# Causal attention unrolled over its groups: score maxima taken two banks at a time, diagonal blocks masked on GpSimd, probabilities times V issued for two steps together

### Which function is being tuned?

```python
# x: (4, 2048, 256), 16 heads of 16, float32
q, k, v = heads(x @ Wq.T + bq), heads(x @ Wk.T + bk), heads(x @ Wv.T + bv)
att = einsum('bhqd,bhkd->bhqk', q, k) / sqrt(256)
att = softmax(where(tril, att, -inf))
y = einsum('bhqk,bhkd->bhqd', att, v)            # heads joined again
x = layernorm(x + y @ Wo.T + bo)
# then per row: x_q = round(x * 127 / max|x|) as int8, x_q @ weight_q.T, scales, bias
x = layernorm(x + quantized_ffn(x))
```

### What was edited?

The search for maxima is cut into pieces of two banks (1,024 columns), and the ring becomes two slots of two banks. Whole blocks of two heads are one VectorE reduction. On the diagonal a query tile's keys are divided: the 128x128 blocks on the diagonal itself are matmuls of their own, four to a bank; ScalarE copies two banks of them to memory, GpSimd masks that copy, and VectorE reduces it some pieces later. The keys below the diagonal go in pieces "under" and "mid", reduced from the banks. The splitting of the maxima into three parts moves from VectorE to GpSimd. All 16 groups are written out. Probabilities times V is issued in every second step, for the steps three and two behind. The last group keeps three score banks, where it had six.

```diff
-MAXT = [(c, h, i, kc) for c in range(NC) for h in range(HG) for i in range(TPC) for kc in range(c + 1)]
-NMAX = len(MAXT)
-MAX_END = [max(t for t, m in enumerate(MAXT) if m[0] == cc) for cc in range(NC)]
 STILES = HG * NSTEP
-assert RING == PS_RING and STILES % PS_RING == 1
-assert NSTEP % PSLOTS == 0
+assert PSLOTS == 4 and all(f % 2 == 0 for f in FIRST)
+
+
+
+
+
+
+
+TILES = (0, 2, 3, 1)
+ROW = [TILES.index(i) for i in range(TPC)]
+
+
+def chunk_pieces(c):
+
+    order = [("diag", c, hp) for hp in range(2)] + [("under", c, hp) for hp in range(2)] + [("mid", c)]
+    return order + [("full", c, hp, i, kc) for hp in range(2) for i in range(TPC) for kc in range(c)]
+
+
+PIECES = [m for c in range(NC) for m in chunk_pieces(c)]
...
+def attention_entries(g):
+
+
+    search = pieces_of(g + 1) if g + 1 < GROUPS else []
+    slots = spread([1] * len(search), [width(s)[1] for s in range(NSTEP)]) if search else [[]] * NSTEP
+    steps = [[search[e] for e in slot] for slot in slots]
+    if g + 1 == GROUPS:
+        steps[2].append(("rows", g, NC - 1))
+    if g:
+        steps[3].append(("out", g - 1, NC - 1))
     for c in range(NC - 1):
-        if not g.last:
-            steps[MAX_STEP[c] + 4].append(("rows", g.after(1), c))
-        steps[LAST[c] + LAG + 4].append(("out", g, c))
+        steps[LAST[c] + 4].append(("out", g, c))
     return steps
...
+        ring_ps = [banks[:, PS_RING + 1 + 2 * b:PS_RING + 3 + 2 * b, :] for b in range(2)]
...
+        def product(ps, g, c, h, i, kc, keys):
+
+            return nc.tensor.matmul(ps, q_stack[:KS, g % RING, c, h, i * P:(i + 1) * P],
+                                    k_stack[:KS, g % RING, kc, h, keys], start=True, stop=True)
+
+        def fill_piece(ps, g, m):
+
+            kind, c = PIECES[m][:2]
+            if kind == "diag":
+                for b in range(2):
+                    for r, i in enumerate(TILES):
+                        last = product(ps[:, b, r * P:(r + 1) * P], g, c, 2 * PIECES[m][2] + b, i, c,
+                                       slice(i * P, (i + 1) * P))
+            elif kind == "under":
+                for b in range(2):
+                    h = 2 * PIECES[m][2] + b
+                    product(ps[:, b, 0:3 * P], g, c, h, 3, c, slice(0, 3 * P))
+                    last = product(ps[:, b, 3 * P:CH], g, c, h, 1, c, slice(0, P))
+            elif kind == "mid":
+                for h in range(HG):
+                    last = product(ps[:, h // 2, (h % 2) * 2 * P:(h % 2 + 1) * 2 * P], g, c, h, 2, c, slice(0, 2 * P))
+            else:
+                hp, i, kc = PIECES[m][2:]
+                for b in range(2):
+                    last = product(ps[:, b, :], g, c, 2 * hp + b, i, kc, slice(0, CH))
+            return last
...
-        def take_max(dve, g, t):
-
-            c, h, i, kc = MAXT[t]
-            bank = entry_bank("scores", g, t)
-            slot, ps = max_part[c][:, h * TPC + i, kc:kc + 1], ring_ps[bank]
-            keys = (i + 1) * P
-            dve.wait_ge(ring_filled, entry_number("scores", g, t) + 1)
-            if kc < c:
-                last = nc.vector.reduce_max(slot, ps, AX_X)
-            else:
-                dve.nop(nofuse=True)
-                last = nc.vector.tensor_tensor_reduce(
-                    out=masked_tile[:, bank, 0:keys], in0=ps[:, 0:keys], in1=causal[:, CH - keys:],
-                    scale=1.0, scalar=LOWEST, op0=ALU.add, op1=ALU.max, accum_out=slot)
-            last.then_inc(ring_taken, 1)
...
+            if kind != "diag":
+                dve.wait_ge(ring_filled, ENTRY[("piece", g, m)] + 1)
+            if kind == "under":
+                heads = slice(2 * piece[2], 2 * piece[2] + 2)
+                flat = part[:].rearrange("p h r w -> p h (r w)")
+                nc.vector.tensor_reduce(flat[:, heads, 3 * (c + 5) - 3:3 * (c + 5) + 1],
+                                        ps.rearrange("p b (r k) -> p b r k", k=P), AX_X, ALU.max
+                                        ).then_inc(ring_taken[slot], 1)
+            elif kind == "mid":
+                nc.vector.tensor_reduce(part[:, :, ROW[2], c + 2], ps.rearrange("p b (r k) -> p (b r) k", k=2 * P),
+                                        AX_X, ALU.max).then_inc(ring_taken[slot], 1)
+            elif kind == "full":
+                hp, i, kc = piece[2:]
+                nc.vector.tensor_reduce(part[:, 2 * hp:2 * hp + 2, ROW[i], 1 + kc], ps, AX_X, ALU.max
+                                        ).then_inc(ring_taken[slot], 1)
+            for (cc, hp), at in DIAG_AT.items():
+                if m == at + REDUCE_LATER:
+                    reduce_diag(dve, g, cc, hp)
+            for cc in range(NC - 1):
+                if m == PIECE_END[cc] + REDUCE_LATER:
+                    collect_max(dve, g, cc)
+            if g and m == REDUCE_LATER:
+                collect_max(dve, g - 1, NC - 1)
...
+        def reduce_diag(dve, g, c, hp):
+
+            d = diag_number(g, c, hp)
+            dve.wait_ge(diag_masked, d + 1)
+            nc.vector.tensor_reduce(max_part[c][:, 2 * hp:2 * hp + 2, :, 1 + c], diag_tile[:, d % 2], AX_X, ALU.max
+                                    ).then_inc(diag_reduced, 1)
+
+        def collect_max(dve, g, c):
+
+            k = NC * g + c
+            if k:
+                dve.wait_ge(max_split_ready, k)
+            if c == NC - 1:
+                last = slot_of(("piece", g, NPIECE - 1))
+                dve.wait_ge(ring_taken[last[0]], last[1])
+            dve.wait_ge(diag_reduced, diag_number(g, c, 1) + 1)
+            nc.vector.tensor_reduce(neg_max[:, :, 2:4], max_part[c][:, :, 1:3, :], AX_X, ALU.max, negate=True)
+            nc.vector.tensor_reduce(neg_max[:, :, 0:2], max_part[c][:, :, 0:4:3, :], AX_X, ALU.max, negate=True
+                                    ).then_inc(max_collected, 1)
...
+            d = diag_number(g, *PIECES[m][1:])
+            slot, turn = slot_of(entry)
+            act.wait_ge(ring_filled, ENTRY[entry] + 1)
+            if d > 1:
+                act.wait_ge(diag_reduced, d - 1)
+            nc.scalar.activation(diag_tile[:, d % 2].rearrange("p b r k -> p b (r k)"), ring_ps[slot], ACT.Copy
+                                 ).then_inc(ring_taken[slot], 1)
+
+        def mask_diag(pool, g, c, hp):
+
+            d = diag_number(g, c, hp)
+            slot, turn = slot_of(("piece", g, DIAG_AT[(c, hp)]))
+            tile = diag_tile[:, d % 2].rearrange("p b r k -> p (b r) k")
+            pool.wait_ge(ring_taken[slot], turn)
+            nc.gpsimd.affine_select(out=tile, in_=tile, compare_op=ALU.is_ge, fill=LOWEST, base=0,
+                                    pattern=[[0, 2 * TPC], [-1, P]], channel_multiplier=1).then_inc(diag_masked, 1)
+
+        def split_max(pool, g, c):
+
+            k = NC * g + c
+            split, negated = max_split[:, c % 2], neg_max[:].rearrange("p h i -> p (h i)")
+            pool.wait_ge(max_collected, k + 1)
+            if k > 1:
+                pool.wait_ge(ring_filled, ENTRY[("rows", *divmod(k - 2, NC))] + 1)
+            nc.gpsimd.tensor_copy(split[:, 0], negated).then_inc(split_chain, 1)
+            pool.wait_ge(split_chain, (SPLIT_LINKS - 1) * k + 1)
+            nc.gpsimd.tensor_tensor(out=max_rest[:], in0=negated, in1=split[:, 0], op=ALU.subtract
+                                    ).then_inc(split_chain, 1)
+            pool.wait_ge(split_chain, (SPLIT_LINKS - 1) * k + 2)
+            nc.gpsimd.tensor_copy(split[:, 1], max_rest[:]).then_inc(split_chain, 1)
+            pool.wait_ge(split_chain, (SPLIT_LINKS - 1) * k + 3)
+            nc.gpsimd.tensor_tensor(out=split[:, 2], in0=max_rest[:], in1=split[:, 1], op=ALU.subtract
+                                    ).then_inc(max_split_ready, 1)
...
-        def each_group(eng, group):
-
-            group(Group(0, 0))
-            turns = (GROUPS - 2) // RING
-            with eng.Fori(0, turns) as it:
-                for k in range(1, RING + 1):
-                    group(Group(it, k))
-            for n in range(turns * RING + 1, GROUPS):
-                group(Group(0, n))
...
+                for g in range(GROUPS):
+                    for s, step in enumerate(attention_entries(g)):
                         for h in range(HG):
                             scores(g, s, h)
-                            for entry in step[(len(step) * h + HG - 1) // HG:(len(step) * (h + 1) + HG - 1) // HG]:
-                                fill(pe, *entry)
-                            if behind and h == place:
-                                times_v(*behind)
-
-                each_group(pe, group)
-                final = Group(0, GROUPS - 1)
-                for s in range(NSTEP - LAG, NSTEP):
-                    times_v(final, s)
-                fill(pe, "out", final, NC - 1)
+                            for entry in beside(step, h):
+                                fill(pe, entry)
+                            if s % 2 and h == 1:
```

(177 more changed lines are left out.)

207 lines of the change are left out of this document (102 added, 105 removed).

### What does the profiler show before the change?

One profiled execution on the slowest core, in us unless ns is written; L12 is line 12 of the kernel. 1 busy time (PEld: TensorE's weight loads), 2 busy tenths in 40 slices (PEclk: granted clock), 3 DMA queues, 4 the chain that ended last, 5 costly groups with the idle time before them and its releaser, 6 DMA issues. The chain is left out here.

```text
span 2145.9 us, 44266 instructions
## 1 busy us (share of the span) xinstructions
PE 1971.5 (92%) x11988; PEld 799.2 (37%) x11988; DVE 1717.8 (80%) x4621; ACT 1445.3 (67%) x3048; POOL 362.6 (17%) x381
## 2 busy tenths in 40 slices
PE   8585699999999999999999999999999999997774
PEld 5343343333333333333333333333333333325663
DVE  3284589888989798989888888888888888704997
ACT  4332247777777677777777777677777777795776
POOL 5221120101010101010101010101010101114664
PEclk9897899999999999999999999999999999999996
DMA  6987950162524253443435261617070700013432
GB/s 210 192 225 197 188 196 8 15 77 25 68 33 60 32 62 39 57 45 47 49 45 55 38 66 27 65 29 82 11 83 10 88 4 10 7 48 91 146 119 78
DMA packets 177690, 157.08 MB, mean 73 GB/s; under 512 B 44656, under 2 KB 160880, under 8 KB 177456
## 3 DMA queue, kind: packets, MB, share of 16 engines
q1 hardware_dynamic: 176640, 153.65, 41.3%
q10 hardware_dynamic: 816, 0.59, 0.1%
HBM read 94.70 MB, written 59.51 MB: 72 GB/s over the span
## 5 line engine op out<-in xcount | busy, mean ns | idle before, releaser
L882 ACT ACTIVATE probs<-banks 128x512 f32<-128x512 f32 (+3 forms) x2560 | 1185.4, 543 | 421.3 <-PE banks L832 416.4
L412 DVE TENSOR_REDUCE max_part<-banks 128x1 f32<-128x512 f32 x1536 | 1004.3, 684 | 102.1 <-PE banks L389 93.9
L832 PE MATMUL banks<-q_stack,k_stack 99*128 99x512 bf16 (+3 forms) x2560 | 842.6, 352 | 17.2 <-issue 8.5
L389 PE MATMUL banks<-k_stack,q_stack 96*128 96x512 bf16 (+3 forms) x2560 | 808.2, 350 | 26.7 <-DMA k_stack<-k_parts 25.0
L415 DVE CUSTOM_DVE_ANT_0 masked_tile<-banks,causal 128x128 f32<-128x128 f32 (+3 forms) x1024 | 484.1, 483 | 162.2 <-PE banks L389 159.7
L849 PE MATMUL banks<-probs,v_group 128*32 128x512 f32 (+3 forms) x5120 | 601.4, 542 | 5.1 <-ACT probs L882 2.9
L832 PEld LDWEIGHTS banks<-q_stack,k_stack 99*128 99x128 bf16 x2560 | 239.9, 97 | 664.0 <-ACT probs L882 481.4
L810 POOL TENSOR_SCALAR_AFFINE_SELECT probs<-probs 128x512 f32<-128x512 f32 x256 | 162.8, 636 | 1469.9 <-ACT probs L882 1469.9
L389 PEld LDWEIGHTS banks<-k_stack,q_stack 96*128 96x128 bf16 x2560 | 251.6, 98 | 227.8 <-DMA k_stack<-k_parts 25.9
L849 PEld LDWEIGHTS banks<-probs,v_group 128*32 128x32 f32 x5120 | 101.4, 108 | 207.9 <-issue 103.9
L598 PE MATMUL banks<-xT,wT 128*128 128x512 f32 x256 | 123.3, 609 | 0.8 <-DVE wT L702 0.8
(11 more groups left out here) (72 smaller groups left out, 982.4 us busy)
## 6 DMA issues: line engine op xcount, KB each, us to landing
q_stack<-q_parts SPq DMA_DIRECT2D x96, 256.0 KB, 15.1
k_stack<-k_parts SPq DMA_DIRECT2D x96, 256.0 KB, 16.7
x_in<-in_L_attn_x SPq DMA_DIRECT2D x32, 512.0 KB, 4.9
v_scratch<-v_pad SPq DMA_DIRECT2D x16, 1024.0 KB, 5.8
v_group<-v_scratch SPq DMA_DIRECT2D x16, 1024.0 KB, 24.2
q_parts<-parts SPq DMA_DIRECT2D x32, 384.0 KB, 5.0
k_parts<-parts SPq DMA_DIRECT2D x32, 384.0 KB, 2.4
y_scratch<-y_stage SPq DMA_DIRECT2D x64, 128.0 KB, 2.0
```

The lines of the kernel that those rows point to most:

```text
L389: last = nc.tensor.matmul(ps[:, 0:cols], q_stack[:KS, g.slot, c, h, i * P:(i + 1) * P], k_stack[:KS, g.slot, kc, h, 0:cols], start=True, s ...
L412: last = nc.vector.reduce_max(slot, ps, AX_X)
L832: nc.tensor.matmul(scores_bank(g, t)[:, 0:w], k_stack[:, g.slot, j // TPC, h, (j % TPC) * P:(j % TPC + 1) * P], q_stack[:, g.slot, c, h, o ...
L882: nc.scalar.activation(probs[:, s % PSLOTS, h, 0:w], scores_bank(g, t)[:, 0:w], ACT.Exp, scale=SCALE).then_inc(exps_done, 1)
```

### What were the times without the change?

| | |
|---|---|
| time, median of 3 (lowest, highest) | 2151.49 us (2149.88, 2153.05) |
| span of the profiled execution | 2145.9 us |
| TensorE matmuls busy | 1971.5 us (92%) x11988 |
| VectorE busy | 1717.8 us (80%) x4621 |
| ScalarE busy | 1445.3 us (67%) x3048 |
| GpSimd busy | 362.6 us (17%) x381 |
| 1200 to 1300 us: PE, DVE, ACT, POOL busy | 99.38, 89.39, 74.36, 10.17 us |
| granted TensorE clock, 1200 to 1300 us | 1.00 |
| longest wait of PE, 1000 to 1214 us | 2.8 us at L832, "issue" |

### What was predicted before the run?

TensorE was taken to bound attention; 74 us from pairs and 14 us from seams, against 8 to 56 us for small matmuls, cut its work some 30 to 80 us, with 16 to 64 us returning as waits: 2135 us, between 2085 and 2195.

### Did it help?

Run time went up by 7.5%.

The changed kernel took 2311.7 us (2308.05 to 2312.62), beside 2150.68 us for the kernel before in the same measurement: a ratio of 1.0748, interval 1.0733 to 1.0763. It is slower by 161 us, outside the forecast range and on the other side of it.

A forecast was written before the change was run, and what follows sets the result against it.

The forecast's parts named there:

- sum of waits: Waits of TensorE returning in attention, from ScalarE running dry, its added copies and VectorE's two slots: 16 to 64 us in all.
- eight copies of about 1.0 us, some 8 us on top of 78: ScalarE in each group of attention: copies of 1,024 columns, about 1.0 us each, adding some 8 us to its work.
- VectorE's lighter search lies off the path: Steady attention: TensorE is busy 99.38 of 100 us, VectorE 89.39, so lightening VectorE's search does not act on the pace.
- pairs of products shorten TensorE's work: Products with V on TensorE: 20 of 40 switches go, some 0.23 us each, 4.6 us a group, 74 us in all.
- a pair of 1.9 us outlasts the three banks of exponentials: Score banks hold 1.8 us of exponentials, a pair holds TensorE about 1.9 us, so ScalarE runs dry once in two steps.
- small matmuls: TensorE, 48 more a group: 128-column matmuls may not hide weight loads, costing 0.5 to 3.5 us a group, 8 to 56 us.
- seams of the loop: Waits between turns of the group loop: 2.8 us each for five turns, so writing the groups out gives 14 us.
- strongest way to the other side: Attention: ScalarE, 86 us of work and 0.9 us dry per pair, sets 107 us a group, 2185 us; slower overall had 0.40.

### Why was the prediction wrong?

The forecast was 2135 us, a small gain; the kernel took 2311.7 us, beside 2150.7 before.

**The main cause is the way of the diagonal blocks through ScalarE, GpSimd and VectorE, and the step of the prediction that failed is its sum of waits, 1 to 4 us a group.** With VectorE reducing these blocks straight from the banks, unmasked, and the rest of the change in place, the kernel took 2218.2 us: 93.5 of the 161 us go. With single products it was worth 67 us (2251.4 to 2184.6), still the largest part. The prediction had this as "eight copies of about 1.0 us, some 8 us on top of 78", load for a ScalarE that was 74% busy, and had no term for what the copies wait for or what waits behind them. The length was right, 1.05 us, and it did not matter most.

In the 15 groups that have a search beside them this path costs 87 us (1688.6 against 1601.7). The copies' own time is 30 us of it: so much came back with the same copies run at the same places but with nobody waiting for them, about 0.25 us for each copy. The wait for a free tile is 28.7 us: ScalarE, whose stream holds the exponentials too, stood once a group for 1.0 us until VectorE had reduced an earlier copy, and behind it TensorE stood for 1.7 us and in seven of 14 such places fell to half its clock; with four tiles instead of two for the copies that wait was gone, and the 15 groups took 28.7 us less. That leaves 28 us which no run takes apart. The traces put 21.3 us of it to VectorE: 30 times its reduction of a second copy (1.21 us) came ahead of the normalising of finished output, whose slot of the ring TensorE needed next, and TensorE stood for 0.71 us. These waits stand in the changed kernel and in the one with four tiles, and in neither of the two with pairs of products and no hand-over (blocks reduced in the banks, with and without the idle copies). No wait of TensorE is put down to ScalarE's copying out of a slot. That the 21.3 us would go with these waits is not shown by a run.

**That VectorE's lighter search lies off the path was half right.** It bought nothing, as the prediction said. But with two slots, and with the copies to reduce besides, TensorE waited for VectorE 53 us in the 15 groups of the changed kernel, against 2.7 before.

**That pairs of products shorten TensorE's work was right; that it would be a net gain was not.** Forecast was 0.23 us a pair saved, measured 0.21 (the 0.23 took a score matmul of 512 columns as 0.21 us; by its own figure of 0.22 it would be 0.20). The prediction also saw that a pair of 1.9 us outlasts the three banks of exponentials, but put all waits together at 1 to 4 us a group. In the kernel before with the pairs alone, ScalarE stood dry for 1.64 us after a pair, the waits come to an estimated 5.5 us a group (63 us saved on switches and 18.8 us lost in all, over 15 groups), and the kernel took 2171.5 us instead of 2152.8. In the changed kernel, where the banks were already late, the pairs cost more: with single products it took 2251.4 us, 60 us less. Without the diagonal copies the same edit was worth 34 us (2218.2 to 2184.6), so pairs and copies together cost more than the sum of each alone.

**The last group was left out of the sum.** The change takes it from six score banks to three, and before the change ScalarE had work there nearly all the time (it idled 2.1 us ahead of its exponentials, and 23.5 with three banks). From the last search matmul to the last score it went from 73.3 to 98.1 us. With five banks in the last group, and pairs as in the changed kernel, it was 80.9 us; with single products and three banks, 90.2 us.

**The small matmuls were priced too high.** The prediction allowed 8 to 56 us for weight loads that do not hide. After the first of eight matmuls of 128 columns the next matmul of another kind started 0.45 us later (1112.31 to 1112.76), 0.056 us for each, and nothing was lost to them. The seams of the loop were priced at 14 us, for five turns; the trace before has three such waits, 8.5 us in all, and the changed kernel none.

**The strongest way to the other side named the right engine, but for its work and not for its waits.** It had ScalarE set the pace with 86 us of work and 0.9 us dry after each pair, for 107 us a group and 2185 us, a loss of 34 us where 161 came. A group took 112.6 us (1688.6 over 15), from 103.7, and ScalarE was still only 73% busy in the stretch from 1200 to 1300 us.

What stays open: with the pairs and the copies both undone, the 15 groups still take 19.5 us more than before (1575.7 against 1556.2). The search by two banks, the split on GpSimd and the groups written out are left in that kernel, and no run separates them. Its trace points to the two slots: TensorE waited there for VectorE 21.2 us, against 2.7 before. VectorE had 148 us less to do in the changed kernel, and none of the kernels that kept its lighter search came out below the kernel before.

### What carries over to other kernels?

An engine at 74% busy may have no room for work that hands a buffer on, when its stream runs in order and the engine that sets the pace waits on it through three banks: price such work by what stands behind it in the queue and by what it itself waits for, not by its length alone. Do so on every engine that the work passes: here the receiving reduction on VectorE came ahead of an instruction whose buffer TensorE needed. Before two pieces of TensorE's work are joined, compare their time with the work that the full buffers hold for the next engine; when it is longer, the shorter switch comes back as a wait. Look at the last turn of a pipeline by itself, as there another engine can set the pace and the buffers that a change takes can be the ones that it lived on.

### What was not expected of the hardware?

- A run of eight bfloat16 matmuls of 128 columns, each with a weight load of its own of 98 ns (the loads overlap), kept a pace of 0.056 us a matmul. The Trainium skill's "TensorE: Matmul & The Clock Gate", section "Back-to-back issue gap", gives about 56 ns for an isolated matmul of that width and about 81 ns sustained with weight loads. The trace agrees with the first figure and not with the second, and the measurement decides.
- After a wait of 1.72 us TensorE was granted 0.50 for the next two microseconds; the same wait at the same place of the next group left it at 1.00. Over 14 such waits, the clock fell behind seven, strictly every second one, and what decides between them is open. With that wait gone, the clock not granted between 400 us and the last search matmul went from an estimated 13.6 us at full speed to 1.7.
- ScalarE copies 1,024 columns in 1.05 us from the banks and in 1.07 us from memory, and VectorE's maximum of 1,024 columns takes 1.22 us from the banks and 1.21 from memory, less than twice the 0.684 us for 512.
